# A constant table copied over a slot table, in place of indirect writes of its empty rows

## The chip, the cores and the metric

The kernel runs on one core of a Trainium2 chip. The metric is device time in microseconds of one execution. A core has five engines that run their own instruction streams and wait for one another through semaphores: PE multiplies matrices into PSUM banks, DVE and ACT do elementwise work and reductions, POOL does elementwise work and issues indirect transfers, SP issues transfers. SP, ACT and POOL can each start transfers, on queues of their own; the transfers of all queues are moved by the same 16 DMA engines.

## The reference

The input x is 2 sequences of 2048 tokens with 256 features. It is normalized, and the result goes into two branches whose outputs are added to x:

```python
xn  = layernorm(x)
Q, K, V = [spike(layer_norm(xn @ W.T + b, g, beta) - 1.0) for each of q, k, v]
# 16 heads: Hamming similarity of Q and K plus a position bias, times V, then spike,
# an output projection, layer norm and spike
logits = xn @ router_w.T                    # 8 experts
scores, expert_idx = top_k(softmax(logits), 2)
h   = xn @ up_proj[e];  hidden = silu(h[:256]) * h[256:];  y_e = hidden @ down_proj[e]
out = x + attention(xn) + sum over the two chosen experts of gate * y_e
```

## The kernel before

Tokens stand in 32 tiles of 128. The program runs through these stages, one behind the other on PE.

**First stage, to about 48 us.** x is loaded in five chunks, DVE and POOL normalize it into `xn`, PE transposes it, ACT copies the transposes to `xT` (`keep_xT`), PE computes the router's logits and ACT copies those (`keep_lgT`). ACT goes through this in groups of four tiles, `for g in range(NT // RG)`. Four of the 24 pieces of the experts' weights are treated in the same loop: at g = 2 to 5 ACT rounds piece g - 2 (`piece_upper`, L460) and POOL computes the rest (`piece_lower`, L661). The pieces come one by one from SP (`load_piece`, L342) into the two halves of `ew_f`: piece n is issued when POOL has finished piece n - 2. Behind the loop ACT rounds the projection's weights (`halve_weights`), and the projection begins.

**Projection, about 48 to 155 us.** Tile by tile PE multiplies `xT` with the q, k and v weights (`project`), ACT squares, DVE sets spikes. Meanwhile DVE routes the tokens: each token gets two places in a slot table `slot_x` in HBM, of 71 tiles of 128 rows and 258 columns, sorted by expert. When the places are known (`placed`), POOL writes each tile's rows of `xn` there with two indirect transfers (L680); the writes of tile t wait until tile t + 2 is projected (`LEAD` = 3).

Experts' counts are padded to whole tiles, so the table has 9088 rows for 8192 entries. The 896 rows that no token takes get zeros and a mark in the last column. DVE calculates where they are (`rest_of_routing`), and POOL writes them with seven indirect transfers (L687) from `pad_rows`, two behind each of the tiles 3, 4 and 5 and one behind tile 6. `pads_done` counts them. ACT waits for it at m = 11 (L517), before piece 11's place in `ew` is written, since `pad_rows` lies in that memory; SP waits for it before the table is read.

**Experts, about 166 to 365 us.** SP loads tiles of the table into `ex` (L354), PE applies the owning expert's weights, POOL writes the results with indirect transfers to `slot_y` (L695).

**Attention and end, about 352 to 441 us.** PE computes attention and the output projection; POOL, DVE and ACT add the parts, SP stores.

The order on each engine is the order of the code. Nothing is rearranged by a scheduler.

Of the kernel before, what the change touches and what calls it, by code (L numbers as in the profile page):

```python
# [11 lines left out]
I32 = mybir.dt.int32  # L12
# [4 lines left out]
P = 128  # L17
# [10 lines left out]
SLOTS = SLOT_TILES * P  # L28
PADS = SLOTS - B * N * TOPK
PC = PADS // P  # L30
ROW = D + 2
Y_ROWS = TOPK * B * N + 2 * PADS
X_CHUNKS = [(0, 4), (4, 8), (8, 16), (16, 24), (24, NT)]
# [13 lines left out]
XT_TILES = NT - RG  # L47
PAD_TILE = 3
LAG = 3
# [15 lines left out]
def spiking_moe(nc, x, w_all, router, bias, gain, beta, scale, experts, ident, ident_b, toep, far_map, far_pick,  # L65
                head_mask, before, route_const, pad_mark, out):
    with ExitStack() as ctx:
# [49 lines left out]
        owner = keep("owner", [P, SLOT_TILES], I32)  # L117
        pad_i = keep("pad_i", [P, PC], I32)
        eps_c = keep("eps_c", [P, 1])
# [20 lines left out]
        put = place_in(r_w + PAD_PIECE * 2 * PW * 4)  # L140
        pad_rows = put("pad_rows", [P, PC, ROW])
        w_rt = put("w_rt", [P, KC, E])
# [34 lines left out]
        owner_w = put("owner_w", [P, SLOT_TILES, E])  # L177
        pad_w = put("pad_w", [P, PC, E])
        pad_f = put("pad_f", [P, PC])
        rc = put("rc", [P, route_const.shape[1]])  # L180
# [35 lines left out]
        def part(bank, h):  # L216
# [22 lines left out]
            xstat_done xvar_done xrstd_done xn_done xs_ready x_turned xT_ready logitsT logitsT_set routed  # L239
            chosen_set ranked gap_set gate_exp gates_set placed pads_placed pads_marked pads_done scattered  # L240
            q_turned xh_set xl_set qT_set proj_done ssq_done std_done heron spk_done kv_done
# [84 lines left out]
        def _(sp):  # L326
# [29 lines left out]
            sp.wait_ge(s["scattered"], 16 * TOPK * NT)  # L356
            sp.wait_ge(s["pads_done"], 16 * PC)
            sp.wait_ge(s["piece_l"], PIECES - POOL_PIECES)
# [35 lines left out]
        def _(act):  # L394
# [33 lines left out]
            def sum_biases():  # L428
                act.wait_ge(s["w_summed"], KC * G4)
                for g in range(G4):  # L430
                    nc.scalar.activation(junk[0:2, g, :], bias_f[:, g * D:(g + 1) * D], ACT.Copy,
                                         accum_out=b_mean[:, 0, g:g + 1]).then_inc(s["b_summed"], 1)
# [17 lines left out]
            def piece_upper(n, m, i=None):  # L450
# [9 lines left out]
                nc.scalar.activation(piece(n, 0), ew_f[:, u, :], ACT.Copy).then_inc(s["piece_h"], 1)  # L460

            act.wait_ge(s["w_in"], 16)
            for n in range(KC * G4):
                sum_weights(n)
            for g in range(NT // RG):
                keep_xT(2 * g)
                keep_xT(2 * g + 1)
                if g == NT // RG - 1:
                    halve_biases()
                    halve_weights(0)  # L470
                if g >= 1:
                    keep_lgT(g - 1)
                if g == 1:
                    act.wait_ge(s["bias_in"], 32)
                    sum_biases()
                if g == 6:
                    act.wait_ge(s["xT_ready"], 1)
                    keep_xh(0)
                if 2 <= g < 6:
                    piece_upper(g - 2, g - 2)  # L480
# [28 lines left out]
            def project(t, m, i):  # L509
                if not early(t, 4):  # L510
                    keep_qT(t - 4, m - 4)
                if not (num(t) and t >= NT - 1):
                    keep_xh(t + 1, m + 1)
                late = late_piece(m, i)
                if m == 11:
                    act.wait_ge(s["bias_set"], 1)
                    act.wait_ge(s["pads_done"], 16 * PC)  # L517
                if late:
                    piece_upper(late[0], late[1], i)
                if m == 0:  # L520

                    nc.scalar.activation(rstd[:, 0, 0:1], eps_c[:, 0:1], ACT.Sqrt)
                if early(t, 4):
                    for n in ((4, 5), (), (6, 7), ())[t]:
                        piece_upper(n, n)
                squares(t, m)
                if m % 2 == 1:
                    deviations(t, m)
# [99 lines left out]
        def _(pool):  # L628
# [3 lines left out]
            def step(ins):  # L632
                order[0] += 1
                ins.then_inc(s["pool_order"], 1)
# [5 lines left out]
            g.memset(ones_b[:, :], 1.0).then_inc(s["ones_set"], 1)  # L640
            step(g.memset(pad_rows[:, :, :], 0.0))
            step(g.memset(ones_r[:, :].bitcast(F32), 1.0))
# [6 lines left out]
            settled()  # L649

            pool.dma_start(pad_rows[:, :, D:ROW], pad_mark).then_inc(s["pads_marked"], 16)

# [20 lines left out]


            pool.wait_ge(s["placed"], 1)
            for t in range(NT):
                if t + LEAD <= NT:
                    pool.wait_ge(s["proj_done"], G3 * (t + LEAD))
                for k in range(TOPK):
                    pool.indirect_dma_start(slot_x, bass.IndirectOffsetOnAxis(ap=pos[:, k, t:t + 1], axis=0),  # L680
                                            xn[:, t, :], None).then_inc(s["scattered"], 16)
                if t == PAD_TILE:
                    pool.wait_ge(s["pads_placed"], 1)
                    pool.wait_ge(s["pads_marked"], 16)
                if t >= PAD_TILE:
                    for c in range(2 * (t - PAD_TILE), min(2 * (t - PAD_TILE) + 2, PC)):
                        pool.indirect_dma_start(slot_x, bass.IndirectOffsetOnAxis(ap=pad_i[:, c:c + 1], axis=0),  # L687
                                                pad_rows[:, c, :], None).then_inc(s["pads_done"], 16)

# [42 lines left out]
        def _(dve):  # L732
# [86 lines left out]
            dve.wait_ge(s["b_halved"], 1)  # L819
            dve.wait_ge(s["pool_order"], 7)  # L820
            v.scalar_tensor_tensor(bias_r[0:2, :], bias_h[:, :].bitcast(F32), second_row[:, 1:2], bias_f[:, :],
# [10 lines left out]
            consts = []  # L832
            for width in (E, E * NT, SLOT_TILES, PC, NT):
                consts.append(rc[:, at:at + width])
                at += width
            rev, keep_run, tile_start, pad_no, y_place = consts
            step(v.tensor_copy(xn[:, :, D], y_place))
# [38 lines left out]
            settled()  # L876
            total, padded, ends_e, starts, lead, filled, gap = (per_e[:, i, :] for i in range(7))

            step(v.tensor_scalar(per_i[:, 0, :], run_c[:, :, NT - 1], float(P - 1), None, ALU.add))
            step(v.tensor_copy(total, run_c[:, :, NT - 1]))  # L880
            settled()
# [9 lines left out]
            step(v.tensor_tensor_scan(ends_e, one_e, padded, 0.0, ALU.mult, ALU.add))  # L891
            step(v.tensor_tensor_scan(filled, one_e, total, 0.0, ALU.mult, ALU.add))
            settled()
# [12 lines left out]
            def rest_of_routing():  # L906

                step(v.tensor_tensor(lead, filled, total, ALU.subtract))
                settled()
                step(v.tensor_tensor(gap, starts, lead, ALU.subtract))  # L910

                step(v.tensor_tensor(owner_w[:, :, 0:E - 1], tile_start.unsqueeze(2).broadcast_to([P, SLOT_TILES, E - 1]),
                                     ends_e[:, 0:E - 1].unsqueeze(1).broadcast_to([P, SLOT_TILES, E - 1]), ALU.is_ge))
                settled()

                all_pe = [P, PC, E]
                step(v.tensor_tensor(pad_w[:, :, :], pad_no.unsqueeze(2).broadcast_to(all_pe),
                                     gap.unsqueeze(1).broadcast_to(all_pe), ALU.is_ge))
                settled()
                step(v.tensor_reduce(owner_f[:, :], owner_w[:, :, 0:E - 1], axis=AXX, op=ALU.add))  # L920
                step(v.tensor_tensor(pad_w[:, :, :], pad_w[:, :, :], total.unsqueeze(1).broadcast_to(all_pe), ALU.mult))
                settled()
                step(v.tensor_copy(owner[:, :], owner_f[:, :]))
                step(v.tensor_reduce(pad_f[:, :], pad_w[:, :, :], axis=AXX, op=ALU.add))
                settled()
                step(v.tensor_tensor(pad_f[:, :], pad_f[:, :], pad_no, ALU.add))
                settled()
                v.tensor_copy(pad_i[:, :], pad_f[:, :]).then_inc(s["pads_placed"], 1)

# [175 lines left out]
        def _(pe):  # L1105
# [9 lines left out]

            pe.wait_ge(s["pool_order"], 7)
            for _ in range(WARM):
# [162 lines left out]

            pe.wait_ge(s["pads_placed"], 1)
            w4 = experts_of(0, 4)
# [170 lines left out]
```

## Time and profile before

| | |
|---|---|
| median of 3 runs | 445.08 us (442.82 to 445.41) |
| the profiled execution | 442.86 us, of which the span from first to last instruction 441.1 us |
| mean granted TensorE clock | 0.94 |
| busy share of the span | PE 86%, DVE 62%, ACT 53%, POOL 48% |
| DMA | 58.98 MB, 134 GB/s over the span |

The profile is of one execution. Times in rows are microseconds from the span's start unless marked ns. "PEclk" is TensorE's granted clock as a share of full speed. A row of the timeline has start, duration, engine, line, operation, and in brackets how long the engine idled before it and what released it; consecutive equal rows are merged (x2). An engine name that ends in q is its instruction queue: what it issues or waits for there.

### The profile page before, as it was taken

The numbers are of one execution on the slowest core, as the hardware profiler recorded it, in microseconds if no ns is written. First come the engines' busy times: TensorE is split into PE (matmuls) and PEld (weight loads), VectorE is DVE, ScalarE is ACT, GpSimd is POOL, SyncE is SP. The second block draws the span as 40 slices with busy tenths as digits, with TensorE's granted clock in tenths as the row PEclk, the third lists the DMA queues.
The fourth block names the chain that finished last, engine by engine and source line by source line (L and its number), as shares of the span: only waits on it lengthen the run. The fifth ranks groups of instructions, "written<-read, shape, count | busy, mean of one in ns | idle before, by whom it ended". The sixth has DMA issues, their size and how long they took to land.

```text
span 441.1 us, 9172 instructions
## 1 busy us (share of the span) xinstructions
PE 377.8 (86%) x2517; PEld 309.1 (70%) x2526; DVE 273.4 (62%) x774; ACT 232.4 (53%) x752; POOL 212.9 (48%) x213
## 2 busy tenths in 40 slices
PE   5489869948999918999999999999999998999840
PEld 1233858948999906888888888888888875666630
DVE  5799898736788705444554444445545434479994
ACT  1465746827888814445445544554454434566650
POOL 5252436777676750233333333333333332489983
PEclk9799688997999976999999999999999999999995
DMA  8842112434455222534443433444334313982222
GB/s 259 261 163 73 46 50 92 139 124 151 143 169 185 105 91 65 171 121 124 125 119 119 128 123 119 122 126 122 119 123 127 117 52 122 379 311 95 97 74 95
DMA packets 40433, 58.98 MB, mean 134 GB/s; under 512 B 6295, under 2 KB 27927, under 8 KB 40409
## 3 DMA queue, kind: packets, MB, share of 16 engines
q1 hardware_dynamic: 31712, 38.53, 29.0%
q0 software_dynamic: 6848, 18.70, 11.7%
q10 hardware_dynamic: 1848, 1.47, 1.1%
q8 instruction: 11, 0.18, 0.2%
q14 instruction: 14, 0.11, 0.1%
HBM read 35.79 MB, written 22.89 MB: 133 GB/s over the span
## 4 chain that ended last, share of the span: by engine, by line
PE 50%; POOL 11%; issue 10%; DVE 5%; ACT 4%; DMA 3%; SPq 1%; DVEq 0%; POOLq 0%; ACTq 0%
PE bank L1111 14%; PE bank L1113 13%; PE bank L1112 13%; POOL xres L721 4%; POOL xres L714 3%; PE bank L1238 3%; PE bank L1254 3%; POOL slot_x L680 2%; PE bank L1189 2%; DVE exT_l L932 2%; ACT gact L539 2%; POOL rstd L706 1%; DMA ex<-slot_x 1%; ACT junk L501 1%; PE bank L1309 1%
## 5 line engine op out<-in xcount | busy, mean ns | idle before, releaser
L695 POOL DMA_INDIRECT slot_y<-ey,dest x71 | 68.4, 964 | 137.8 <-ACT ey L555 107.9
L999 DVE TENSOR_TENSOR hid<-gact,bank 128x256 f32<-128x256 f32 x71 | 29.9, 421 | 77.6 <-ACT gact L539 77.6
L680 POOL DMA_INDIRECT slot_x<-xn,pos x64 | 63.8, 997 | 29.1 <-issue 12.8
L1111 PE MATMUL bank<-ew,exT_h 128*128 x142 | 63.6, 448 | 5.1 <-DVE exT_l L932 5.0
L539 ACT ACTIVATE gact<-bank 128x256 f32<-128x256 f32 x71 | 27.2, 384 | 65.1 <-PE bank L1113 65.1
L1112 PE MATMUL bank<-ew,exT_h 128*128 x142 | 56.6, 399 | 0.0
L1113 PE MATMUL bank<-ew,exT_l 128*128 x142 | 56.6, 399 | 0.0
L1113 PE MATMUL bank<-w_h,xT_l 128*128 128x256 f32 x192 | 55.6, 290 | 0.0
L1111 PE MATMUL bank<-w_h,xT_h 128*128 128x256 f32 x192 | 55.6, 290 | 0.0
L1112 PE MATMUL bank<-w_l,xT_h 128*128 128x256 f32 x192 | 55.6, 290 | 0.0
L1111 PE MATMUL bank<-ew,hidT_h 128*128 x142 | 45.6, 321 | 1.0 <-DVE hidT_l L1003 1.0
L501 ACT ACTIVATE junk<-bank 128x256 bf16<-128x256 f32 x96 | 35.6, 378 | 19.8 <-PE bank L1113 19.6
L549 ACT ACTIVATE hidT_h<-bank 128x256 fp32r<-128x256 f32 x71 | 27.3, 384 | 33.2 <-PE bank L1254 33.2
L1003 DVE TENSOR_TENSOR hidT_l<-bank,hidT_h 128x256 fp32r<-128x256 f32 x71 | 30.1, 424 | 21.1 <-ACT hidT_h L549 21.1
L1112 PE MATMUL bank<-ew,hidT_h 128*128 x142 | 40.0, 281 | 0.0
L1113 PE MATMUL bank<-ew,hidT_l 128*128 x142 | 40.0, 281 | 0.0
L1111 PEld LDWEIGHTS bank<-w_h,xT_h 128*128 128x128 f32 x192 | 38.7, 202 | 0.0
L1113 PEld LDWEIGHTS bank<-w_h,xT_l 128*128 128x128 f32 x192 | 38.5, 200 | 0.0
L1112 PEld LDWEIGHTS bank<-w_l,xT_h 128*128 128x128 f32 x192 | 38.4, 200 | 0.0
L932 DVE TENSOR_TENSOR exT_l<-bank,exT_h 128x256 fp32r<-128x256 f32 x71 | 29.6, 417 | 12.7 <-ACT exT_h L544 12.7
L1111 PEld LDWEIGHTS bank<-ew,exT_h 128*128 128x128 f32 x142 | 27.2, 192 | 12.5 <-issue 9.4
L1238 PE MATMUL bank<-id_f,ex 128*128 128x128 f32 x142 | 27.7, 279 | 9.4 <-DMA ex<-slot_x 9.4
(193 smaller groups left out, 956.8 us busy)
## 6 DMA issues: line engine op xcount, KB each, us to landing
ex<-slot_x SPq DMA_DIRECT2D x71, 129.0 KB, 2.0
y_tok<-slot_y SPq DMA_DIRECT2D x8, 1024.0 KB, 13.7
ew_f<-experts SPq DMA_DIRECT2D x24, 256.0 KB, 2.9
xres<-x SPq DMA_DIRECT2D x16, 256.0 KB, 2.8
out<-xres SPq DMA_DIRECT2D x16, 256.0 KB, 2.1
xn<-x SPq DMA_DIRECT2D x6, 512.0 KB, 11.2
slot_y<-ey,dest POOLq DMA_INDIRECT x71, 2.4
xn<-x SPq DMA_DIRECT2D x4, 256.0 KB, 3.7
```

Source lines behind the costliest of these rows:

```text
L501: nc.scalar.activation(junk[:, i, :], proj_ps[r][i], ACT.Square, accum_out=ssq[:, r, i:i + 1]).then_inc(s["ssq_done"], 1)
L539: nc.scalar.activation(gact[:, m % 2, :], h_ps[m % 2][:, 0:F], ACT.Silu).then_inc(s["gact_done"], 1)
L549: nc.scalar.activation(flat2(hidT_h[:, m % 2, :, :]), hT_ps[m % 2], ACT.Copy).then_inc(s["hidh_set"], 1)
L680: pool.indirect_dma_start(slot_x, bass.IndirectOffsetOnAxis(ap=pos[:, k, t:t + 1], axis=0), xn[:, t, :], None).then_inc(s["scattered"], 16)
L695: pool.indirect_dma_start(slot_y, bass.IndirectOffsetOnAxis(ap=dest[:, m % 4:m % 4 + 1], axis=0), ey[:, m % 4, :], None).then_inc(y_out[m ...
L932: v.tensor_tensor(flat2(exT_l[:, m % 2, :, :]), ex_ps[m % 2], flat2(exT_h[:, m % 2, :, :]).bitcast(F32), ALU.subtract).then_inc(s["exl_set ...
L999: v.tensor_tensor(hid[:, m % 2, :], gact[:, m % 2, :], h_ps[m % 2][:, F:2 * F], ALU.mult).then_inc(s["hid_done"], 1)
L1003: v.tensor_tensor(flat2(hidT_l[:, m % 2, :, :]), hT_ps[m % 2], flat2(hidT_h[:, m % 2, :, :]).bitcast(F32), ALU.subtract).then_inc(s["hidl_ ...
L1111: mm(dst, a_h, b_h, start=first, stop=False)
L1112: mm(dst, a_h, b_l, start=False, stop=False)
L1113: return mm(dst, a_l, b_h, start=False, stop=last)
L1238: last = turn(ex_ps[m % 2][:, c * P:(c + 1) * P], ex[:, u, c * P:(c + 1) * P], id_f[:, :])
```

## The change

A constant table `blank_rows` of the size of `slot_x` comes in as a new input of 9088 x 258 floats: zeros and marks in every row. ACT copies it over `slot_x` with four plain transfers from HBM to HBM, issued at g = 2 of its first loop, ahead of that group's `piece_upper`. POOL waits for the copy (`blanked`) before its first indirect write of tokens, which then overwrite 8192 of the rows. The seven indirect transfers, `pad_rows`, its memset and its load, and the DVE instructions that calculated the places are gone. ACT's wait at m = 11 is on `blanked`.

```diff
+BLANKS, BLANK_AT = 4, 2
...
+            def blank_slots():
+                act.wait_ge(x_in[-1], 16 * B)
+                for q in range(BLANKS):
+                    rows = slice(q * SLOTS // BLANKS, (q + 1) * SLOTS // BLANKS)
+                    act.dma_start(slot_x[rows, :].rearrange("(p r) d -> p (r d)", r=16),
+                                  blank_rows[rows, :].rearrange("(p r) d -> p (r d)", r=16)).then_inc(s["blanked"], 16)
...
+                if g == BLANK_AT:
+                    blank_slots()
...
                 if m == 11:
                     act.wait_ge(s["bias_set"], 1)
-                    act.wait_ge(s["pads_done"], 16 * PC)
+                    act.wait_ge(s["blanked"], 16 * BLANKS)
...
-            step(g.memset(pad_rows[:, :, :], 0.0))
-            pool.dma_start(pad_rows[:, :, D:ROW], pad_mark).then_inc(s["pads_marked"], 16)
...
+            pool.wait_ge(s["blanked"], 16 * BLANKS)
             pool.wait_ge(s["placed"], 1)
             for t in range(NT):
...
-                if t == PAD_TILE:
-                    pool.wait_ge(s["pads_placed"], 1)
-                    pool.wait_ge(s["pads_marked"], 16)
-                if t >= PAD_TILE:
-                    for c in range(2 * (t - PAD_TILE), min(2 * (t - PAD_TILE) + 2, PC)):
-                        pool.indirect_dma_start(slot_x, bass.IndirectOffsetOnAxis(ap=pad_i[:, c:c + 1], axis=0),
-                                                pad_rows[:, c, :], None).then_inc(s["pads_done"], 16)
...
             def rest_of_routing():
-                step(v.tensor_tensor(lead, filled, total, ALU.subtract))
...
-                v.tensor_copy(pad_i[:, :], pad_f[:, :]).then_inc(s["pads_placed"], 1)
+                v.tensor_copy(owner[:, :], owner_f[:, :]).then_inc(s["owned"], 1)
```

On ACT, groups g = 1 (its end) to g = 3 of the first loop stand like this before; `ew<-ew_f` is `piece_upper`, `xT<-bank` is `keep_xT`, `lgT<-bank` is `keep_lgT`:

```order
L413 ACTIVATE xT<-bank 128x512 [waits x_turned] x2
L418 ACTIVATE lgT<-bank 8x512 [waits logitsT]
L460 ACTIVATE ew<-ew_f 128x512 [waits piece_in0]
L413 ACTIVATE xT<-bank 128x512 [waits x_turned] x2
L418 ACTIVATE lgT<-bank 8x512 [waits logitsT]
L460 ACTIVATE ew<-ew_f 128x512 [waits piece_in1]
```

And in the change (its line numbers are others: L406 is `keep_xT`, L411 `keep_lgT`, L453 `piece_upper`):

```order
L406 ACTIVATE xT<-bank 128x512 [waits x_turned] x2
L411 ACTIVATE lgT<-bank 8x512 [waits logitsT]
L460 DMA slot_x<-blank_rows 48x12212 [waits x_in4]
L460 DMA slot_x<-blank_rows 48x12212 x3
L453 ACTIVATE ew<-ew_f 128x512 [waits piece_in0]
L406 ACTIVATE xT<-bank 128x512 [waits x_turned] x2
L411 ACTIVATE lgT<-bank 8x512 [waits logitsT]
L453 ACTIVATE ew<-ew_f 128x512 [waits piece_in1]
```

Four transfers now stand ahead of the first `piece_upper`, the first of them behind a wait for the last chunk of x. Each goes as 48 contiguous rows of 12212 floats (48,848 bytes).

On POOL, from the first write of tokens to those of tile 4, before:

```order
L680 DMA slot_x<-xn,pos 9088x258 [waits proj_done,placed]
L680 DMA slot_x<-xn,pos 9088x258
L680 DMA slot_x<-xn,pos 9088x258 [waits proj_done]
L680 DMA slot_x<-xn,pos 9088x258
L680 DMA slot_x<-xn,pos 9088x258 [waits proj_done]
L680 DMA slot_x<-xn,pos 9088x258
L680 DMA slot_x<-xn,pos 9088x258 [waits proj_done]
L680 DMA slot_x<-xn,pos 9088x258
L687 DMA slot_x<-pad_rows,pad_i 9088x258 [waits pads_marked,pads_placed]
L687 DMA slot_x<-pad_rows,pad_i 9088x258
L680 DMA slot_x<-xn,pos 9088x258 [waits proj_done]
L680 DMA slot_x<-xn,pos 9088x258
```

And in the change:

```order
L681 DMA slot_x<-xn,pos 9088x258 [waits proj_done,placed,blanked]
L681 DMA slot_x<-xn,pos 9088x258
L681 DMA slot_x<-xn,pos 9088x258 [waits proj_done]
L681 DMA slot_x<-xn,pos 9088x258
L681 DMA slot_x<-xn,pos 9088x258 [waits proj_done]
L681 DMA slot_x<-xn,pos 9088x258
```

The first write has one more wait, and the seven writes L687 between the tokens' writes are gone.

## Rows read from the trace of the kernel before

**Rows 1.** The page's chain of work that ended last, shares by engine.
```profile
PE 50%; POOL 11%; issue 10%; DVE 5%; ACT 4%; DMA 3%; SPq 1%; DVEq 0%; POOLq 0%; ACTq 0%
```

**Rows 2.** Busy time by stretch: each engine's us (instructions), granted clock, DMA share, GB/s.
```profile
71.00:89.00 18.00, 18.00 (x171) 17.74 (x170) 14.05 (x46) 14.74 (x60) 13.40 (x13) 1.00 0.42 125
97.00:100.00 3.00, 0.00 (x0) 0.00 (x0) 0.69 (x1) 2.72 (x12) 2.23 (x3) 0.61 0.36 113
100.00:105.00 5.00, 4.20 (x22) 3.97 (x23) 4.18 (x13) 3.01 (x13) 3.84 (x4) 0.55 0.40 143
```

**Rows 3.** The chain from 0 to 100 us: start, us, what.
```profile
88.47 0.30 issue
88.77 0.13 POOL slot_x L687
88.90 8.01 issue
96.91 0.06 ACTq L460
```

**Rows 4.** Line L687: duration ns min/median/max and starts; then its transfers.
```profile
L687 POOL DMA_INDIRECT slot_x<-pad_rows,pad_i x7: 956/960/1176, 77.4 to 93.8; - x7
...
DMA to landing us min/median/max: 2.7/3.0/3.5
```

**Rows 5.** PE's timeline: first matmuls of five tiles of the projection, before and behind the gap.
```profile
87.89 0.36 PE L1189 MATMUL bank<-bias_r,ones_r 128*128 128x256 f32 x1
...
90.59 0.36 PE L1189 MATMUL bank<-bias_r,ones_r 128*128 128x256 f32 x1
...
101.17 0.58 PE L1189 MATMUL bank<-bias_r,ones_r 128*128 128x256 f32 x1 [0.61 <-DVE xT_l L798]
...
105.41 0.36 PE L1189 MATMUL bank<-bias_r,ones_r 128*128 128x256 f32 x1
...
108.11 0.36 PE L1189 MATMUL bank<-bias_r,ones_r 128*128 128x256 f32 x1
```

**Rows 6.** POOL's timeline: the first and the last writes of tokens.
```profile
64.86 1.06 POOL L680 DMA_INDIRECT slot_x<-xn,pos  x1 [4.42 <-DVE pos L904]
...
155.21 0.96 POOL L680 DMA_INDIRECT slot_x<-xn,pos  x1 [0.47 <-PE bank L1113]
...
161.54 0.96 POOL L680 DMA_INDIRECT slot_x<-xn,pos  x1 [0.31 <-issue]
```

**Rows 7.** ACT's timeline from 27 to 48 us.
```profile
27.49 0.61 ACT L460 ACTIVATE ew<-ew_f 128x512 fp32r<-128x512 f32 x1
...
34.53 0.61 ACT L460 ACTIVATE ew<-ew_f 128x512 fp32r<-128x512 f32 x1
...
37.37 0.61 ACT L460 ACTIVATE ew<-ew_f 128x512 fp32r<-128x512 f32 x1
...
39.71 0.59 ACT L418 ACTIVATE lgT<-bank 8x512 f32<-8x512 f32 x1 [0.78 <-PE bank L1143]
...
43.59 1.06 ACT L442 ACTIVATE bias_h<-bias_f 2x1024 fp32r<-2x1024 f32 x1 [2.03 <-DVE bias_f L815]
```

**Rows 8.** Transfers under way at 8 to 10 us, by queue: packets, MB, share of 16 engines.
```profile
q10 hardware_dynamic: 164, 0.61, 78.5%
q1 hardware_dynamic: 163, 0.16, 24.4%
```

**Rows 9.** The same from 376 to 390 us: tables of results and one fetch of instructions.
```profile
q1 hardware_dynamic: 2659, 5.28, 102.7%
q8 instruction: 1, 0.02, 0.5%
```

**Rows 10.** ACT's queue: two transfer issues at the start, the shortest and a typical one.
```profile
3.95 0.24 ACTq L402 DMA_DIRECT2D second_row<-ident  x1
...
5.39 0.45 ACTq L405 DMA_DIRECT2D id_b<-ident_b  x1
```

**Rows 11.** SP's queue: the issues of pieces 2 and 3; line L342's transfers.
```profile
29.47 0.33 SPq L342 DMA_DIRECT2D ew_f<-experts  x1
33.48 0.33 SPq L342 DMA_DIRECT2D ew_f<-experts  x1
...
DMA to landing us min/median/max: 2.5/2.6/5.5
```

**Rows 12.** PE's timeline: the first matmul of the projection.
```profile
48.45 0.55 PE L1189 MATMUL bank<-bias_r,ones_r 128*128 128x256 f32 x1
```

More of the change, by code:

```diff
@@ L28 @@
 SLOTS = SLOT_TILES * P
-PADS = SLOTS - B * N * TOPK
-PC = PADS // P
 ROW = D + 2
-Y_ROWS = TOPK * B * N + 2 * PADS
+Y_ROWS = TOPK * B * N + SLOTS
 X_CHUNKS = [(0, 4), (4, 8), (8, 16), (16, 24), (24, NT)]
@@ L47 @@
 XT_TILES = NT - RG
-PAD_TILE = 3
+BLANKS, BLANK_AT = 4, 2
 LAG = 3
@@ L65, in spiking_moe @@
 def spiking_moe(nc, x, w_all, router, bias, gain, beta, scale, experts, ident, ident_b, toep, far_map, far_pick,
-                head_mask, before, route_const, pad_mark, out):
+                head_mask, before, route_const, blank_rows, out):
     with ExitStack() as ctx:
@@ L117, in spiking_moe @@
         owner = keep("owner", [P, SLOT_TILES], I32)
-        pad_i = keep("pad_i", [P, PC], I32)
         eps_c = keep("eps_c", [P, 1])
@@ L140, in spiking_moe @@
         put = place_in(r_w + PAD_PIECE * 2 * PW * 4)
-        pad_rows = put("pad_rows", [P, PC, ROW])
         w_rt = put("w_rt", [P, KC, E])
@@ L177, in spiking_moe @@
         owner_w = put("owner_w", [P, SLOT_TILES, E])
-        pad_w = put("pad_w", [P, PC, E])
-        pad_f = put("pad_f", [P, PC])
         rc = put("rc", [P, route_const.shape[1]])
@@ L239, in spiking_moe @@
             xstat_done xvar_done xrstd_done xn_done xs_ready x_turned xT_ready logitsT logitsT_set routed
-            chosen_set ranked gap_set gate_exp gates_set placed pads_placed pads_marked pads_done scattered
+            chosen_set ranked gap_set gate_exp gates_set placed owned blanked scattered
             q_turned xh_set xl_set qT_set proj_done ssq_done std_done heron spk_done kv_done
@@ L356, in _ @@
             sp.wait_ge(s["scattered"], 16 * TOPK * NT)
-            sp.wait_ge(s["pads_done"], 16 * PC)
             sp.wait_ge(s["piece_l"], PIECES - POOL_PIECES)
@@ L819, in _ @@
             dve.wait_ge(s["b_halved"], 1)
-            dve.wait_ge(s["pool_order"], 7)
+            dve.wait_ge(s["pool_order"], 6)
             v.scalar_tensor_tensor(bias_r[0:2, :], bias_h[:, :].bitcast(F32), second_row[:, 1:2], bias_f[:, :],
@@ L832, in _ @@
             consts = []
-            for width in (E, E * NT, SLOT_TILES, PC, NT):
+            for width in (E, E * NT, SLOT_TILES, NT):
                 consts.append(rc[:, at:at + width])
                 at += width
-            rev, keep_run, tile_start, pad_no, y_place = consts
+            rev, keep_run, tile_start, y_place = consts
             step(v.tensor_copy(xn[:, :, D], y_place))
@@ L876, in _ @@
             settled()
-            total, padded, ends_e, starts, lead, filled, gap = (per_e[:, i, :] for i in range(7))
+            padded, ends_e, starts = (per_e[:, i, :] for i in range(3))
             step(v.tensor_scalar(per_i[:, 0, :], run_c[:, :, NT - 1], float(P - 1), None, ALU.add))
-            step(v.tensor_copy(total, run_c[:, :, NT - 1]))
             settled()
@@ L891, in _ @@
             step(v.tensor_tensor_scan(ends_e, one_e, padded, 0.0, ALU.mult, ALU.add))
-            step(v.tensor_tensor_scan(filled, one_e, total, 0.0, ALU.mult, ALU.add))
             settled()
@@ L906, in rest_of_routing @@
             def rest_of_routing():
-                step(v.tensor_tensor(lead, filled, total, ALU.subtract))
-                settled()
-                step(v.tensor_tensor(gap, starts, lead, ALU.subtract))
                 step(v.tensor_tensor(owner_w[:, :, 0:E - 1], tile_start.unsqueeze(2).broadcast_to([P, SLOT_TILES, E - 1]),
@@ L914, in rest_of_routing @@
                 settled()
-                all_pe = [P, PC, E]
-                step(v.tensor_tensor(pad_w[:, :, :], pad_no.unsqueeze(2).broadcast_to(all_pe),
-                                     gap.unsqueeze(1).broadcast_to(all_pe), ALU.is_ge))
+                step(v.tensor_reduce(owner_f[:, :], owner_w[:, :, 0:E - 1], axis=AXX, op=ALU.add))
                 settled()
[L920 to L927, printed above, removed]
-                v.tensor_copy(pad_i[:, :], pad_f[:, :]).then_inc(s["pads_placed"], 1)
+                v.tensor_copy(owner[:, :], owner_f[:, :]).then_inc(s["owned"], 1)
             def keep_exl(j, m):
@@ L1113, in three @@
                 return mm(dst, a_l, b_h, start=False, stop=last)
-            pe.wait_ge(s["pool_order"], 7)
+            pe.wait_ge(s["pool_order"], 6)
             for _ in range(WARM):
@@ L1278, in expert @@
                     turn_hid(j - 1, m - 1)
-            pe.wait_ge(s["pads_placed"], 1)
+            pe.wait_ge(s["owned"], 1)
             w4 = experts_of(0, 4)
@@ L1421 @@
         np.broadcast_to(np.arange(SLOT_TILES) * P, (P, SLOT_TILES)),
-        np.arange(PC)[None, :] * P + no[:, None],
         TOPK * (first_token[None, :] + no[:, None]),
     ], axis=1).astype(np.float32)
-    pad_mark = np.stack([TOPK * (B * N + np.arange(PC)[None, :] * P + no[:, None]), np.full((P, PC), -1)], axis=2)
+    blank_rows = np.zeros((SLOTS, ROW), np.float32)
+    blank_rows[:, D] = TOPK * B * N + np.arange(SLOTS) - 1
+    blank_rows[:, D + 1] = -1
     up = w("ffn_up_proj").reshape(E, KC, P, PW)
@@ L1444 @@
         "route_const": route_const,
-        "pad_mark": pad_mark.astype(np.float32),
+        "blank_rows": blank_rows,
     }
```

## The prediction

> **What bounds the kernel now.** I read the chain of work that ended last first. PE holds half of it, POOL 11%, and 10% is "issue", time in which the engine waited for nothing that the profile shows [rows 1]. PE's half says that what delays PE's sequence of projection, experts and attention delays the end. So I looked for the places at which all engines stand. The busy time by stretch shows one: from 97 to 100 us PE does nothing, and from 100 to 105 us it runs at a granted clock of 0.55, where it had 1.00 before [rows 2]. The chain says why: behind POOL's issue of a padding transfer there are 8.01 us of "issue", and then ACT's queue goes on with a piece [rows 3]. That is ACT's wait at m = 11 for `pads_done`. The last of the seven padding transfers is issued at 93.8 us, takes 0.96 us of POOL and lands 3.0 us later [rows 4], which is the 96.9 us at which ACT goes on.
>
> **What the stall costs.** PE's timeline gives it. A tile takes 90.59 - 87.89 = 2.70 us on either side of the gap (108.11 - 105.41 = 2.70 too); from 90.59 to 105.41 two tiles took 14.82 us [rows 5]. The stall and the low clock behind it cost 14.82 - 5.40 = 9.4 us. Nothing makes that up later: POOL follows PE. Its last waits for PE end at 155.21 us, and then it writes six transfers, to 161.54 us [rows 6]. That tail starts when the projection ends, wherever that is.
>
> **What the change takes away.** (1) The 9.4 us, if `blanked` is there by ACT's m = 11. (2) Seven transfers of POOL, some 7 x 1.26 us with the 0.30 us between them [rows 3, 4], and a memset, a load and seven or so small DVE instructions. I cost these at nothing more: POOL waits for PE at the end [rows 6], and DVE is busy for 14.05 of 18 us next to PE's 18.00 [rows 2]. If that cover were gone, POOL's seven issues would be worth 8.9 us, but those are the same microseconds as in (1).
>
> **What it adds on ACT.** Four issues of 0.24 to 0.45 us [rows 10], 1.8 us, between `keep_lgT` and the piece at 27.49 us [rows 7]. ACT waits for PE at most groups here, so I count nothing; uncovered it is 1.8 us. The wait for the last of x adds none, since ACT stands behind DVE's use of x by then.
>
> **What it adds on the DMA engines.** The copy is 9088 x 258 x 4 = 9.38 MB, read and written. It is under way from about 28.4 us (issue at 27.5 us, some 0.9 us to the first byte, my estimate from the 2.6 us that a piece of eight 2 KB rows per engine takes in all [rows 11]). No row shows a copy from HBM to HBM, so its duration L is bounded from two sides. At the rate of plain loads (0.61 MB in 78.5% of 16 engines x 2 us, 24.3 GB/s for each engine [rows 8]; 5.28 MB in 102.7% of 16 engines x 14 us [rows 9] give 23) it is 9.38 MB / (16 x 24.3 GB/s) = 24 us. By the only long packet, 16 KB of instructions in 0.5% of 16 engines x 14 us = 1.12 us [rows 9], 586 KB for each engine take 40 us. Nothing speaks for less than 24. I take 28: near the plain loads, which are of its kind, and a sixth more, since both ends lie in HBM. The Trainium skill (HBM Reference, Specifications) gives a domain some 716 GB/s; 18.8 MB would take an estimated 26 us by that, and no row here shows that limit.
>
> What matters is who stands beside it. SP issues pieces 2 and 3 of the experts at 29.47 and 33.48 us [rows 11], and ACT needs them at 34.53 and 37.37 us [rows 7]. The rows at 8 to 10 us show how two queues share an engine: 164 packets of ACT's queue to 163 of SP's, but 0.61 MB to 0.16 MB, and 78.5% to 24.4% of the time [rows 8]. They take turns packet by packet, and a packet there is one contiguous row, 4 KB against 1 KB. In the new program the copy's row is 48,848 bytes, 12 rows for each engine. At L = 28 us a row holds its engine for 2.3 us. Piece 2 has eight rows on each engine, and each waits its turn behind a row of the copy. Piece 3 stands behind piece 2 in the same queue and gets through only when the copy is about over. So it lands at 28.4 + L + 1.5 us for its own and piece 2's rows + 0.7 us to the semaphore = 30.6 + L, at 58.6 us.
>
> ACT meets that wait at g = 5. Queued behind it are the last copies of transposes, the logits, the biases and the projection's weights, and PE's projection waits for those. Before, the way from that piece (37.37 us) to the first matmul (48.45 us [rows 12]) was 11.1 us, of which ACT waited 0.78 and 2.03 us for others that will be done by then [rows 7]. That leaves 8.3 us. The projection begins at 58.6 + 8.3 = 66.9 us, D = 18.5 us later than before. The places come later by as much, at 64.9 + 18.5 = 83.4 us [rows 6], when the copy (to about 58 us) is done, so POOL's new wait costs nothing, nor does ACT's at m = 11.
>
> **The sum.** 442.86 (the profiled execution: span 441.1 and 1.8 around it) - 9.4 + 18.5 = 452.0 us. The profiled execution is the fastest of those shown; the median is 445.08, 2.2 us higher. At L = 24 it is D = 14.5 and 448 us, at L = 40 it is D = 30.5 and 464 us.
>
> **Rivals.** (a) The copy's rows do not hold the engines: they are cut into small packets, or the pieces' rows are fetched several in a turn. Then pieces 2 and 3 come some 2 us late or in time, only the stall's loss is left, and the time is 433.5 us. For it: a piece lands 2.6 us after its issue [rows 11], so piece 2 has 2.5 us and piece 3 1.3 us to spare before ACT wants it [rows 7]. Against it: in the rows above each packet was one row, and 4 KB rows got their whole time. It decides from rows of 0.2 to 0.3 us down (eight turns in that slack). (b) Between: the pieces pass in bunches, say one bunch of a piece for each of the four transfers of the copy (7 us each at L = 28). Piece 2 lands at about 40 us, piece 3 at 47 us, D is 7 us, and the time 440 us. The Trainium skill (DMA: Bandwidth & Descriptors, Queues, rings and completion order) has engines switch between queues at packet boundaries and a packet typically hold 9 to 17 descriptors; that is the way to (a) or (b). The one-to-one count in rows 8 bears out the turns, and for these rows not the bunches. (c) The copy takes 40 us or more: 464 us. (d) The copy runs on few engines. The code writes 142 rows per transfer; were it split by that into two shares, L is 9.38 MB / (2 x 24.3 GB/s) = 193 us, POOL's first write comes at 221 us in place of 64.9, and the time is near 600 us. Against it: the built program carries 48 rows, which 16 divides. The Trainium skill (DMA: Bandwidth & Descriptors, Why a DMA increments its semaphore by 16 and not by 1) has the number of engines as the largest divisor up to 16 of the slowest dimension: 2 of 142, 16 of 48. No run here shows it.
>
> **How the numbers follow.** The forecast, pieces held up by whole rows with L from 24 to 40 us, has 0.55, and 448 to 464 us as its own range. (a) has 0.28, (b) 0.12, (c) and (d) beyond 464 us 0.05. Against 442.86 us 1%, about what a measurement of this kernel can tell from no change, is 4.4 us. Faster by over 1%: (a) and a little of (b), 0.30. Within 1%: the rest of (b) and the edge of the forecast at L below 24, 0.13. Slower: 0.57. The range has to hold (a) to be right 8 times in 10, so it is 433 to 464 us.
>
> **What would show it.** In the profile after: the gap at 97 us and the seven L687 are gone and the tiles run at 2.70 us throughout (else the 9.4 us fail). The copy's packets are 192 or so, with a queue share of ACT's near 100% over some 28 us. Waits of ACT for `ew_f` before the third and fourth piece of some 20 us together, with the first projection matmul near 67 us: that is the forecast's core. If ACT shows no such wait and the matmul stands near 48 us, it is (a), and the step on turns by whole rows was wrong. If POOL's first write waits long for the copy, (d).

## The result: 2.5% slower

| | before | after |
|---|---|---|
| median | 443.76 us (442.27 to 445.41, 10 runs) | 455.35 us (452.36 to 456.89, 10 runs) |
| the profiled execution | 442.86 us, span 441.1 | 452.69 us, span 450.9 |
| mean granted TensorE clock | 0.94 | 0.93 |

The ratio is 1.0249, 95% interval 1.0222 to 1.0276: 11.6 us between the medians, 9.8 us between the profiled executions.

**The profile after.** The chain of work that ended last, shares by engine and the first of its lines, against [rows 1]:

```profile
PE 58%; POOL 10%; DMA 10%; issue 7%; DVE 7%; ACT 4%; SPq 1%; ACTq 1%; DVEq 0%; POOLq 0%
PE bank L1088 16%; PE bank L1090 15%; PE bank L1089 14%; DMA ew_f<-experts 5%; POOL xres L715 4%; POOL xres L708 3%; PE bank L1166 3%; PE bank L1215 3%; DMA xn<-x 3%; PE bank L1231 2%; DVE exT_l L909 2%; ACT gact L542 2%; POOL rstd L700 1%; DMA ex<-slot_x 1%; POOL slot_x L681 1%
```

"Issue" has lost 3 points, and DMA has gained 7. One event stands out behind each. The first is the stall that [rows 2] and [rows 3] showed. Busy time by stretch, columns as in [rows 2]:

```profile
88.00:150.00 62.00, 62.00 (x561) 60.77 (x561) 50.45 (x147) 51.32 (x202) 44.86 (x46) 1.00 0.48 152
97.00:100.00 3.00, 3.00 (x29) 2.96 (x28) 1.60 (x4) 2.28 (x12) 2.39 (x3) 1.00 0.43 102
100.00:105.00 5.00, 5.00 (x48) 4.93 (x47) 4.16 (x13) 4.01 (x17) 3.67 (x5) 1.00 0.41 156
```

PE is busy without a gap for 62 us, at a granted clock of 1.00: the stall is gone, and with it the 0.55 behind it. The second event is in the chain from 28 to 62 us (start, us, what):

```profile
29.13 0.78 ACTq L460
...
34.88 24.76 DMA ew_f<-experts
59.64 0.02 issue
59.66 0.63 ACT ew L453
```

A piece of the experts' weights, 256 KB, lands 24.76 us after its issue, beside the copy. ACT's timeline shows pieces 0 to 3, of which [rows 7] had 0, 2 and 3 at 27.49, 34.53 and 37.37 us:

```profile
29.96 0.63 ACT L453 ACTIVATE ew<-ew_f 128x512 fp32r<-128x512 f32 x1 [2.09 <-issue]
31.93 0.61 ACT L453 ACTIVATE ew<-ew_f 128x512 fp32r<-128x512 f32 x1
54.35 0.63 ACT L453 ACTIVATE ew<-ew_f 128x512 fp32r<-128x512 f32 x1 [19.30 <-DMA ew_f<-experts]
59.66 0.63 ACT L453 ACTIVATE ew<-ew_f 128x512 fp32r<-128x512 f32 x1 [3.25 <-DMA ew_f<-experts]
```

PE pays for it. Its waits from 30 to 100 us (in all, times, longest), and its timeline with the projection's first matmul and the first ones of three later tiles, against [rows 12] and [rows 5]:

```profile
PE bank L1120 <- ACT xT L406: 17.7, 1, 17.7
```

```profile
67.74 0.36 PE L1166 MATMUL bank<-bias_r,ones_r 128*128 128x256 f32 x1 [0.31 <-DVE w_l L820]
...
92.18 0.36 PE L1166 MATMUL bank<-bias_r,ones_r 128*128 128x256 f32 x1
...
94.93 0.36 PE L1166 MATMUL bank<-bias_r,ones_r 128*128 128x256 f32 x1
...
97.69 0.36 PE L1166 MATMUL bank<-bias_r,ones_r 128*128 128x256 f32 x1
```

The projection starts at 67.74 us in place of 48.45, 19.3 us later. POOL's first and last writes of tokens, against [rows 6]:

```profile
84.63 1.16 POOL L681 DMA_INDIRECT slot_x<-xn,pos  x1 [5.19 <-PE bank L1090]
...
171.16 0.96 POOL L681 DMA_INDIRECT slot_x<-xn,pos  x1 [0.30 <-issue]
```

The last stands 9.6 us later than before's 161.54. So 19.3 us were lost at the start and 9.7 us were won back on the way, and what is behind the table has the same length as before.

The copy itself: its four issues and their landing, then the transfers under way from 28 to 60 us and from 38 to 52 us by queue (packets, MB, share of 16 engines), as in [rows 8]:

```profile
L460 ACTq DMA_DIRECT2D slot_x<-blank_rows x4: 601/617/779, 27.2 to 29.1; - x4
...
DMA to landing us min/median/max: 9.9/19.9/30.0
```

```profile
q10 hardware_dynamic: 256, 9.38, 85.7%
q1 hardware_dynamic: 432, 0.79, 9.0%
```

```profile
q10 hardware_dynamic: 120, 4.30, 88.6%
q1 hardware_dynamic: 119, 0.24, 7.1%
```

The last transfer is issued at 29.1 us and lands 30.0 us later, at 59.1 us; 0.5 us behind that ACT has piece 3. Of the 256 packets 192 are the rows, and 64 are left, 16 for each of the four transfers, one for each engine; below they are called closing packets. 85.7% of 16 engines x 32 us is 439 us of an engine's time, 2.28 us for each row. And from 38 to 52 us the two queues have 120 packets against 119, one for one, while one of them moves 4.30 MB and the other 0.24. By the bytes, 88 of the 120 are rows of the copy and 32 are closing packets.

### The profile page after: what moved, and what is told of

Same layout as the page of the kernel before. It is cut to its first block, busy times and chain, and to the rows that moved or that the text cites. A ratio compares the mean times of both kernels' runs of the same rounds, so it can differ in the third digit from the quotient of the medians.

```text
span 450.9 us, 9158 instructions
## 1 busy us (share of the span) xinstructions
PE 378.1 (84%) x2517; PEld 307.4 (68%) x2526; DVE 270.9 (60%) x765; ACT 232.2 (52%) x752; POOL 203.6 (45%) x204
## 4 chain that ended last, share of the span: by engine, by line
PE 58%; POOL 10%; DMA 10%; issue 7%; DVE 7%; ACT 4%; SPq 1%; ACTq 1%; DVEq 0%; POOLq 0%
PE bank L1088 16%; PE bank L1090 15%; PE bank L1089 14%; DMA ew_f<-experts 5%; POOL xres L715 4%; POOL xres L708 3%; PE bank L1166 3%; PE bank L1215 3%; DMA xn<-x 3%; PE bank L1231 2%; DVE exT_l L909 2%; ACT gact L542 2%; POOL rstd L700 1%; DMA ex<-slot_x 1%; POOL slot_x L681 1%
## 5 line engine op out<-in xcount | busy, mean ns | idle before, releaser
L542 ACT ACTIVATE gact<-bank 128x256 f32<-128x256 f32 x71 | 27.4, 386 | 64.4 <-PE bank L1090 64.4
L504 ACT ACTIVATE junk<-bank 128x256 bf16<-128x256 f32 x96 | 35.7, 378 | 17.6 <-PE bank L1090 17.3
L552 ACT ACTIVATE hidT_h<-bank 128x256 fp32r<-128x256 f32 x71 | 27.4, 385 | 33.4 <-PE bank L1231 33.4
L909 DVE TENSOR_TENSOR exT_l<-bank,exT_h 128x256 fp32r<-128x256 f32 x71 | 29.6, 417 | 13.5 <-ACT exT_h L547 13.5
L1090 PEld LDWEIGHTS bank<-w_h,xT_l 128*128 128x128 f32 x192 | 37.5, 195 | 0.0
L1088 PEld LDWEIGHTS bank<-w_h,xT_h 128*128 128x128 f32 x192 | 37.4, 195 | 0.0
```

What stands on the lines that cost most here:

```text
L504: nc.scalar.activation(junk[:, i, :], proj_ps[r][i], ACT.Square, accum_out=ssq[:, r, i:i + 1]).then_inc(s["ssq_done"], 1)
L542: nc.scalar.activation(gact[:, m % 2, :], h_ps[m % 2][:, 0:F], ACT.Silu).then_inc(s["gact_done"], 1)
L552: nc.scalar.activation(flat2(hidT_h[:, m % 2, :, :]), hT_ps[m % 2], ACT.Copy).then_inc(s["hidh_set"], 1)
L909: v.tensor_tensor(flat2(exT_l[:, m % 2, :, :]), ex_ps[m % 2], flat2(exT_h[:, m % 2, :, :]).bitcast(F32), ALU.subtract).then_inc(s["exl_set ...
L1088: mm(dst, a_h, b_h, start=first, stop=False)
L1090: return mm(dst, a_l, b_h, start=False, stop=last)
```

## The experiments

Theory: the pieces of the experts take turns with the copy, row by row; that delays the projection's start, and the stall's 9.4 us come off. Each run was timed against the kernel before, whose median was 444.90 us beside the first four runs, 443.32 beside the next three, and 444.27 beside the last.

**1. The copy alone, with the seven padding transfers kept** (added to the kernel before; `blank_slots` is the change's):

```diff
+                if g == BLANK_AT:
+                    blank_slots()
...
+            pool.wait_ge(s["blanked"], 16 * BLANKS)
             pool.wait_ge(s["placed"], 1)
```

> The kernel before with the copy of the table added as in the change (POOL waits for it), and the seven padding transfers kept: the added part alone. Theory (the copy's long rows hold the DMA engines, so pieces 2 and 3 come late): the first projection matmul at about 67.7 us as in the changed kernel, the stall at m = 11 stays, 443.8 + 19.3 = 463 us. Rival 1 (the changed kernel's loss comes from what was removed or rearranged, not from the copy): within 3 us of 444. Rival 2 (a delay of the start and the later stall overlap, since POOL's padding only has to follow DVE): about 455.

Measured: 463.51 us (463.06 to 465.01), ratio 1.0427 (1.0391 to 1.0463). Waits of ACT from 20 to 130 us:

```profile
ACT ew L461 <- DMA ew_f<-experts: 23.9, 3, 20.2
ACT ew L461 <- issue: 8.3, 2, 6.1
```

The late pieces are there with the same 23 us or so as after, the first projection matmul stands at 68.65 us, and the stall at m = 11 is there too, 6.1 us of it as ACT's own wait. The two parts add up, and the two rivals (444 and 455 us) are excluded: the copy costs 4.3% of 444.9 us, 19.0 us, and the removal is worth the difference to the change, 1.0427 - 1.0249 = 1.8%, 7.9 us. By the two intervals that is uncertain by some 2 us, so 9.4 us are not excluded.

**2 to 4. The same copy in shorter rows.** The change, with each transfer written as 16 shares of rows of c floats: c = 6106 (24,424 bytes), 3053 (12,212 bytes) and 516 (2,064 bytes).

```diff
-                    act.dma_start(slot_x[rows, :].rearrange("(p r) d -> p (r d)", r=16),
-                                  blank_rows[rows, :].rearrange("(p r) d -> p (r d)", r=16)).then_inc(s["blanked"], 16)
+                    cut_up = "(m a c) -> a m c"
+                    act.dma_start(slot_x[rows, :].rearrange("r d -> (r d)").rearrange(cut_up, a=16, c=6106),
+                                  blank_rows[rows, :].rearrange("r d -> (r d)").rearrange(cut_up, a=16, c=6106)).then_inc(s["blanked"], 16)
```

> The changed kernel with the same bytes copied in rows of 24,424 bytes (twice as many rows, each engine's interleaved so that they are not joined). Theory (turns by whole rows): a row holds an engine about 1.14 us, piece 2 lands about 8 x 1.23 us behind 32.9 us, piece 3 as much later, near 53.5 us; the projection begins near 61.6 us and the time is 447 to 448 us. Rival (the copy's volume, not its rows: engines or HBM are full for 30 us): no change to the changed kernel, about 455 us, piece 3 near 59.7 us.

> The same with rows of 12,212 bytes. Theory: 0.57 us a row, piece 2 lands near 39 us and piece 3 near 44.5 us, the projection begins near 52.6 us, 438 to 439 us. Rival (volume): about 455 us.

> The same with rows of 2064 bytes, as long as the pieces' own. Theory: pieces 2 and 3 land 3 to 4 us behind their issue, ACT hardly waits, the projection begins 1 to 2 us later than before and only the stall at m = 11 is gone: 435 to 436 us. Rival (volume): about 455 us. If issuing 1136 rows takes ACT's queue longer than 48 do, that adds what the issue rows show.

| row of the copy | median | ratio | piece 2, 3 taken by ACT | first projection matmul |
|---|---|---|---|---|
| 48,848 bytes (the change) | 455.35 us | 1.0249 (1.0222 to 1.0276) | 54.35, 59.66 | 67.74 |
| 24,424 bytes | 454.52 us | 1.0214 (1.0181 to 1.0247) | 48.95, 59.09 | 68.30 |
| 12,212 bytes | 445.46 us | 1.0020 (0.9992 to 1.0049) | 44.59, 50.07 | 58.15 |
| 2,064 bytes | 454.45 us | 1.0199 (1.0145 to 1.0253) | 56.53, 58.63 | 69.42 |

Each of the three came out slower than the theory said, and by its time alone run 2 came out as the rival (the copy's volume) expected: 454.52 us against 455, piece 3 at 59.09 us against 59.7. Run 3 speaks against that rival, with 445.46 us against 455, and so do the counts. The turns themselves hold at rows of half the length: from 38 to 52 us the queues' packets stand like this with 24,424 bytes.

```profile
q10 hardware_dynamic: 187, 3.96, 89.6%
q1 hardware_dynamic: 189, 0.35, 8.3%
```

And the shorter the row, the sooner piece 2 comes, down to 12,212 bytes. ACT's timeline there, pieces 2 and 3:

```profile
44.59 0.63 ACT L453 ACTIVATE ew<-ew_f 128x512 fp32r<-128x512 f32 x1 [10.47 <-DMA ew_f<-experts]
50.07 0.63 ACT L453 ACTIVATE ew<-ew_f 128x512 fp32r<-128x512 f32 x1 [3.42 <-DMA ew_f<-experts]
```

But eight turns are not all that a piece waits. SP issued piece 2 here at 31.07 us. Eight turns, each of 0.6 us for the copy's row and 0.1 for the piece's own, are 5.6 us; it was taken 13.5 us behind its issue. With 24,424 bytes it was 17.6 us (issued at 31.37 us) against eight turns of 1.3 us, and in the change itself 22.4 us (32.00 us) against eight turns of 2.37. Without the copy a piece needed 2.6 us in all [rows 11]. Two terms are missing, and the transfers of the change show them: from 32 to 37.2 us, from 37.2 to 52.0 and from 52.0 to 54.4.

```profile
q10 hardware_dynamic: 48, 1.56, 91.5%
...
q10 hardware_dynamic: 128, 4.69, 93.6%
q1 hardware_dynamic: 128, 0.26, 7.1%
...
q10 hardware_dynamic: 16, 0.78, 102.5%
q1 hardware_dynamic: 16, 0.00, 0.4%
```

For 5.2 us behind the issue no packet of the piece's queue (q1) starts, while the copy's go on. Then its 128 rows pass beside 128 packets of the copy, and then its 16 closing packets, one for each engine, beside 16 more rows. So a piece has nine turns and not eight, and it has a late start. The start is 4.3 us in run 2 and 4.7 in run 3, about as long for each length of row; without the copy it is 1.0 us (piece 2 before, issued at 29.47 us, has no packet until 30.45). With both terms the 13.5 us are 4.7 + 9 x 0.7, and 2.5 are left; the 17.6 are 4.3 + 9 x 1.3, and 1.6 are left. In the change two of the nine turns fell on closing packets of the copy, so the 22.4 are 5.2 + 7 x 2.37, and 0.6 are left. Piece 3 has nine turns more, so that run 2 gained next to nothing. Why the first packet comes 4 to 5 us late beside the copy these runs don't show, and it stays open.

With 2,064 bytes something else happens. ACT's queue and the piece behind it:

```profile
26.66 18.13 ACTq L461 DMA_DIRECT2D slot_x<-blank_rows  x4
...
44.84 0.63 ACT L453 ACTIVATE ew<-ew_f 128x512 fp32r<-128x512 f32 x1 [17.59 <-issue]
```

The four issues take 18.13 us in place of 2.7. ACT stands in the issue of 4 x 1136 rows, and its first piece is taken at 44.84 us, so that the whole gain of short rows is lost at another place. That also means that this run says little about turns.

**5. The stall taken away without any copy** (the kernel before, all seven padding transfers behind tile 3):

```diff
-                if t >= PAD_TILE:
-                    for c in range(2 * (t - PAD_TILE), min(2 * (t - PAD_TILE) + 2, PC)):
+                if t == PAD_TILE:
+                    for c in range(PC):
```

> The kernel before, with all seven padding transfers behind tile 3 in place of two behind each tile: no copy, and the stall at m = 11 should all but go (the last padding transfer is issued at about 86 us and lands at 89, ACT comes there at 88.9). Theory (the stall costs PE 9.4 us, and POOL's 71 transfers of 1.27 us are what stands next): POOL becomes the bound of the projection stage, its last write comes at 157 to 158 us in place of 161.5, 440 to 441 us. Rival 1 (POOL is never the bound): 444 - 9.4 = 434 to 435 us. Rival 2 (the stall costs nothing, something else ends the stage): 444 us.

Measured: 442.14 us (440.87 to 443.26), ratio 0.9973 (0.9955 to 0.9991). ACT's wait at that place is down to 1.8 us, from 8.01 [rows 3], and still only 1.2 us come off, less than expected. The view of PE's waits over the whole span, and POOL's last write:

```profile
PE bank L1238 <- DMA ex<-slot_x: 16.6, 2, 15.7
```

```profile
161.15 0.96 POOL L680 DMA_INDIRECT slot_x<-xn,pos  x1 [0.30 <-issue]
```

POOL's last write has hardly moved (161.54 before), and PE waits 15.7 us for the first tile of the table, where it waited 9.2 before. POOL has 71 transfers from 65.60 us on, each some 1.27 us with its gap, and 65.6 + 71 x 1.27 = 156 at the best. From 75.49 us on its transfers follow one another, with at most 0.31 us between them. With the stall gone POOL is next. So the 9.4 us need both halves of the removal: the wait at m = 11 and POOL's seven transfers.

**6. The pieces out of the copy's way** (the change, with pieces 2 to 7 treated behind the projection's tiles 2, 3 and 4, as SP's and POOL's order follows from it):

```diff
-                if 2 <= g < 6:
+                if 2 <= g < 4:
...
-                if early(t, 4):
-                    for n in ((4, 5), (), (6, 7), ())[t]:
+                if early(t, 5):
+                    for n in ((), (), (2, 3), (4, 5), (6, 7))[t]:
```

> The changed kernel, its copy in the same long rows at the same place, with ACT's pieces 2 to 7 taken up later: pieces 2 and 3 at the projection's tile 2, 4 and 5 at tile 3, 6 and 7 at tile 4. Theory (the copy's cost is ACT's wait for pieces 2 and 3, in order ahead of the projection's weights): the projection begins at 48.5 to 51 us although the copy runs to 59 us, the stall at m = 11 is gone, 435 to 440 us. Rival (the copy itself slows the start, through the engines' other memory traffic or the instruction fetches): the projection begins beyond 60 us, 450 us or more.

Measured: 440.83 us (440.57 to 441.45), ratio 0.9946 (0.9929 to 0.9963), just above what was expected. The copy is the same to the byte and lands as late (31.3 us behind the last issue), but nothing that PE's start needs stands behind a piece:

```profile
47.10 0.35 PE L1166 MATMUL bank<-bias_r,ones_r 128*128 128x256 f32 x1 [0.30 <-DVE w_l L820]
```

This is the plainest evidence for the theory's core: the copy is in full flow from 28 to 60 us, and the projection starts 20.6 us sooner than in the change. What the change loses is ACT's wait for two pieces. No run has this order without the copy, so how much of the 440.83 us the order alone is worth stays open. PE now stops once for 6.2 us, near 67 us, behind the later pieces. POOL, though, has pieces 6 and 7 before its first write now:

```profile
72.52 1.43 POOL L681 DMA_INDIRECT slot_x<-xn,pos  x1 [0.18 <-issue]
...
158.35 0.96 POOL L681 DMA_INDIRECT slot_x<-xn,pos  x1 [0.30 <-issue]
```

The first write is at 72.52 us (64.86 before), and from there POOL is the bound: the last is at 158.35 us, 3.2 us ahead of before, and PE waits 13.5 us for the table's first tile.

**7. The copy issued later** (the change at g = 6 in place of 2):

```diff
-BLANKS, BLANK_AT = 4, 2
+BLANKS, BLANK_AT = 4, 6
```

> The changed kernel with the copy issued at g = 6 in place of g = 2, behind the fourth piece. Theory: pieces 2 and 3 are in time and the projection begins near 50 us, but pieces 5 to 7 now stand beside the copy's rows (to about 71 us), ACT waits for them at the projection's tiles 0 and 2, POOL waits for the copy to 71 us, and the time is 448 to 455 us. Rival (only the first loop is tender, the projection has slack for late pieces): 436 to 440 us.

Measured: 445.26 us (444.79 to 446.7), ratio 1.0045 (1.0025 to 1.0065), between the two expectations. The first matmul stands at 48.42 us, so the start is not hit. Pieces 6 and 7 are, in the chain near 60 us and in PE's waits from 44 to 170 us:

```profile
51.55 21.04 DMA ew_f<-experts
...
72.61 0.63 ACT ew L453
```

```profile
PE bank L1166 <- DVE v_spk L940: 11.8, 1, 11.8
```

ACT stands in that wait with the projection's squares behind it, so PE stops for 11.8 us. But PE is not what the time follows here. POOL stands behind pieces 6 and 7 too, and its first and last writes are these:

```profile
75.99 1.16 POOL L681 DMA_INDIRECT slot_x<-xn,pos  x1 [0.18 <-issue]
...
163.40 0.96 POOL L681 DMA_INDIRECT slot_x<-xn,pos  x1 [0.30 <-issue]
```

The first comes 11.1 us later than before; behind its write at 90.16 us POOL waits for PE no more, and the last comes 1.9 us later than before's 161.54. The medians differ by 1.9 us.

**8. Shorter rows and later pieces together** (12,212 bytes as in run 3, and pieces 2 to 7 behind tiles 1, 2 and 3):

```diff
...
-                if 2 <= g < 6:
+                if 2 <= g < 4:
...
-                    for n in ((4, 5), (), (6, 7), ())[t]:
+                    for n in ((), (2, 3), (4, 5), (6, 7))[t]:
```

> The changed kernel with the copy in rows of 12,212 bytes, and with pieces 2 to 7 taken by ACT behind the projection's tiles 1, 2 and 3. Theory: the pieces are late (the earlier run with such rows took pieces 2 and 3 at 44.6 and 50.1 us), but nothing at the projection's start stands behind them, and pieces 6 and 7 are done before POOL's first write is due at about 64 us, so both losses are gone: first projection matmul at 47 us, POOL's first write at 64 to 66 us, the last some 103.4 us behind the first matmul as in the changed kernel, 150 to 152 us in place of 161.5, and the time 433 to 436 us. Rival: POOL's writes end the stage in any case, or the shifted pieces stop PE in the projection (6.2 us near 67 us in the run with later pieces), and the time stays at 439 to 442 us as in that run.

Measured: 438.68 us (437.55 to 439.56), ratio 0.9879 (0.9855 to 0.9904). It is the fastest of all, 1.2% below before, but at the rival's end of the expectation. A row of its chain, its POOL writes, and a row of PE's waits from 44 to 170 us:

```profile
53.66 8.40 DMA ew_f<-experts
```

```profile
70.46 1.16 POOL L682 DMA_INDIRECT slot_x<-xn,pos  x1 [0.18 <-issue]
...
156.30 0.96 POOL L682 DMA_INDIRECT slot_x<-xn,pos  x1 [0.30 <-issue]
```

```profile
PE bank L1216 <- DMA ex<-slot_x: 10.5, 1, 10.5
```

Piece 4 takes 8.40 us beside the copy's end, and for the first 4.0 of them no packet of its queue starts, the late start of runs 2 and 3 again; pieces 6 and 7 come late by it, and POOL's first write is at 70.46 us in place of the 64 to 66 that the theory wanted. Its 64 writes then follow one another to 156.30 us, 5.2 us ahead of before. What is left to win is POOL's start; pieces 6 and 7 behind its first writes was not tried.

## Why the prediction came out as it did

The prediction was 452.0 us in a range of 433 to 464. The profiled execution took 452.69 us, the median is 455.35.

- **The stall's 9.4 us: borne out as a part of this change, not as a price by itself.** Between the profiled executions 19.29 us were lost at the start and 9.83 at the end, so 9.46 us came off. Run 1 against the change gives 7.9 +- 2 us. But run 5 shows that the stall without POOL's relief is worth 1.2 us. The prediction costed POOL's seven transfers at nothing since POOL waits for PE at the end [rows 6]; that cover was the stall itself. It did name the 8.9 us and that they are the same microseconds, and so the sum holds, but it did not say that the 9.4 us depend on them.
- **The copy's duration L = 28 us: somewhat short.** The rows took 192 x 2.28 / 16 = 27.4 us of each engine, and that was the 28; the sixth that the sum put on the plain loads' 24 us was a choice and read from no row. The last transfer landed at 59.1 us, some 30.7 us behind 28.4. Between the rows stood the other queue, with 9.0% of 32 us, 2.9 us, where the sum had 1.5 for it, and gaps. The estimate of 26 us from the Trainium skill (HBM Reference, Specifications) was below both; what these rows show is 9.38 MB each way in some 30 us.
- **Turns by whole rows: shown.** 120 packets to 119 with rows of 48,848 bytes, 187 to 189 with half of that, and piece 3 through 0.5 us behind the copy's end. The Trainium skill (DMA: Bandwidth & Descriptors, Queues, rings and completion order) has engines change queues at packet boundaries, which these counts bear out; its typical 9 to 17 descriptors for a packet are not what this copy had, as 128 rows of piece 2 passed beside 128 packets of the copy. That took away rivals (a) and (b). The same turns carried to other lengths of row came out too short (runs 2 and 3), since the step has eight turns for a piece where the trace has nine, and no late start where it is 4 to 5 us. At the length of the change that did not show in the time, since piece 3 came through with the copy's end in any case; that the two missing terms did no harm there is luck.
- **Piece 3 at 58.6 us: 59.66.** Two misses partly cancel in the 1.1 us, which is luck too: the copy was down at 59.1 us and not at 28.4 + 28 = 56.4, and piece 3 came 0.5 us behind it where the sum had 2.2. From there to the first matmul 8.08 us against 8.3. So D was 19.3 us in place of 18.5.
- **Four issues on ACT at 1.8 us, costed at nothing: 2.7 us, and nothing on the path.** They delayed ACT's first piece by 2.5 us, but pieces 2 and 3 waited for the copy anyway; and in run 6, with no piece in the way, the projection started 1.4 us ahead of before's. The cover is the number of rows: with 4 x 1136 of them it was gone.
- **The new waits for the copy at nothing: right.** POOL's first write waited 5.19 us for PE, not for `blanked`, and ACT went through m = 11.
- **Rivals (c) and (d)** are excluded by the landing at 59.1 us; the 64 packets behind the 192 rows, 16 for each transfer, agree with the 16 engines that the Trainium skill's rule (DMA: Bandwidth & Descriptors, Why a DMA increments its semaphore by 16 and not by 1) gives for 48 rows.
- **The tiles at 2.70 us throughout: 2.75** (94.93 - 92.18), without effect on the whole: from the first matmul to POOL's last write it is 103.4 us, and 113.1 - 9.4 = 103.7 before.
- **What was mis-sized.** Against its own basis, one profiled execution, the sum was off by 0.7 us: D by 0.8, the removal by 0.1 the other way. The median lies 2.7 us above the profiled execution after and 0.9 before (the fastest of its ten runs took 442.27, so the profiled one was near the low end and not the fastest), and that the prediction had not in the sum. Between medians the change cost 11.6 us where 9.1 were worked out.

## What to carry to other kernels

A bulk copy in the background is not free because no one waits for it: list the small transfers on other queues that are due while it runs, and count its rows' time as their turn, with one turn more for each transfer's closing packet and some us until its first row moves. Move those consumers out of the way, or cut the rows to a middle length; rows too long hold the others up, rows too many hold up the engine that issues them. And before a stall is priced by its length, ask which engine is the next to bind once it is gone: here 9.4 us of stall were worth 1.2 by themselves.

## What the runs showed of the hardware that I had not expected

- Plain transfers are not free to issue in any number: four issues of 48 rows took ACT 2.7 us, four of 1136 rows 18.13 us.
- The copy from HBM to HBM took about as long in every length of row from 48,848 to 12,212 bytes: the last landing came 30.0, 32.5 and 33.7 us behind its issue, for 9.38 MB.
- Beside the copy, the first packet of a 256 KB transfer on another queue started 4.3 to 5.2 us behind its issue, about as late with rows of 12,212 as of 48,848 bytes; without the copy it was 1.0 us. Its closing packets took a turn too, so that eight rows on each engine had nine turns.
